# A four-layer kernel on one core: routing made during the last shared-expert tiles, product added at the head of the half

### Which function is being tuned?

```
x = x + tanh(g_xattn[0]) * adjacency(ctx_512, layernorm(x), Wq, Wk, gamma)
x = x + tanh(g_ffn[0])   * moe(layernorm(x))
x = x + tanh(g_xattn[1]) * attention(layernorm(x), ctx_512, ctx_512)
x = x + tanh(g_ffn[1])   * mxfp8_mlp(layernorm(x))
```

```
logits = x @ gate_w.T
scores = softmax(logits)
topk_w, topk_idx = top_k(scores, 2)          # 8 experts
topk_w = topk_w / sum(topk_w)
y = sum over the two of topk_w * (silu(x @ w1[e]) * (x @ w3[e])) @ w2[e]     # 512 -> 352 -> 512
shared = silu(x @ sw1) * (x @ sw3) @ sw2                                      # 512 -> 704 -> 512
out = y + shared
```

### Which lines change?

Four edits in one:

- `y_in(t - 2)` stands at the head of the half, ahead of `low` and `dve_hid`.
- The routing up to the positions is made inside the last tile. The best two are found after i = 2 (tiles 0 to 11), i = 5 (12 to 14) and i = 6 (15); the ranks stand on PE ahead of the last gate/up group; the positions stand ahead of the last half on DVE. `row_hot` is written in two parts, at another address; the product of `tile_hot` by the token number moves to POOL.
- Expert 5's chunks go through ACT at i = 2 to 6. Expert 6's first three chunks are split on ACT ahead of the last silu, as soon as the gate/up group of the last tile's first half is done; the others around and after the last half. Expert 7's first three chunks come before slot 0, the others in slots 0 and 1; PE waits for them in slot 16 only, where expert 7 can first appear.
- The quantizing units begin in slots 2 to 36 instead of 0 to 35. Exp and the four CW instructions come after the last slot.

```
             def half(u):
                 t, h, f, i = u // 2, u % 2, u // (2 * R), u % (2 * R)
+                if h == 0 and t >= 2:
+                    y_in(t - 2)
                 if u > 0:
                     low(u - 1)
...
-                    if t >= 2:
-                        y_in(t - 2)
...
 (a_scalar, last batch)
+                if i == 7:
+                    act.wait_ge(SH.hg_mm, 2 * TT - 1)
+                    fast_hi(act, 8, E - 2, range(NBUF))
                 act_sil(act, SH, HOME, h, u, pair_of(f, i))
...
-                if i >= 2:
-                    fast_hi(act, 7, LATE, (i - 2,))
+                fast_hi(act, 7, LATE, LATE_CHUNKS.get(i, ()))
+            fast_hi(act, 8, E - 2, (NBUF,))
             act_thi(act, SH, HOME, 1, 2 * TT - 1)
-            fast_hi(act, 7, LATE, (NCH - 1,))
+            fast_hi(act, 8, E - 2, range(NBUF + 1, NCH))
+            fast_hi(act, 9, E - 1, range(NBUF))
+        LATE_CHUNKS = {2: (0,), 3: (1, 2), 4: (3,), 5: (4, 5), 6: (6,)}
...
 (a_tensor)
+                    if f == B - 1 and i == 7:
+                        ranks()
                     pe_hg(SH, near(t), t % 2, E - 2 + h, pair_of(f, i))
...
 (a_vector, last batch)
+            late_lo = {3: (0,), 4: (1, 2), 5: (3,), 6: (4, 5)}
+            for i in range(2 * R - 1):
+                half(2 * t0 + i)
+                fast_lo(dve, 7, LATE, late_lo.get(i, ()))
+                if i == 2:
+                    best(range(0, t0))
+                if i == 5:
+                    best(range(t0, TT - 1))
+            best(range(TT - 1, TT))
+            select()
+            v.tensor_tensor(CW[:, :, 0], MX[:, :, 1], MX[:, :, 0], ALU.subtract).then_inc(d12_ok, 1)
+            fast_lo(dve, 7, LATE, (NCH - 1,))
+            positions()
+            half(2 * TT - 1)
             y_in(TT - 2)
+            fast_lo(dve, 8, E - 2, range(1))
+            v.tensor_tensor(tile_hot, ...).then_inc(tile_ok, 1)
+            for p in range(2):
+                dve.wait_ge(xn_st[p], 8 * TT)
+            rows_hot(0)
             low(2 * TT - 1)
+            fast_lo(dve, 8, E - 2, range(1, NBUF))
+            rows_hot(1)
+            v.nop().then_inc(hot_ok, 1)
+            fast_lo(dve, 8, E - 2, (NBUF,))
             y_in(TT - 1)
+            fast_lo(dve, 8, E - 2, range(NBUF + 1, NCH - 1))
...
 (b_gpsimd)
+            pool.wait_ge(tile_ok, 1)
+            for k in range(2):
+                half = tile_hot[:, k * TT:(k + 1) * TT, :]
+                link(nc.gpsimd.tensor_tensor(half, half, TOK..., ALU.mult))
+            nc.gpsimd.nop().then_inc(hot_ok, 1)
...
 (b_tensor)
-            pe.wait_ge(split_l, (E + 2) * NCH)
+            pe.wait_ge(split_l, (E + 1) * NCH)
...
+                if i == LAST_FROM:
+                    pe.wait_ge(split_l, (E + 2) * NCH)
...
 (slots, ACT and DVE alike)
+                if first:
+                    fast_hi(act, 9, E - 1, LAST_CHUNKS[p])
+        LAST_CHUNKS = (range(NBUF, NCH - 2), range(NCH - 2, NCH))
...
-            return [n for n in range(UNITS) if n * 3 // 4 == i]
+            return [n for n in range(UNITS) if 2 + n * 35 // 48 == i]
```

More of the change, by code:

```diff
@@ L563, in turn_rows, with ranks @@
                 pe_tx(SH, near(t), t % 2)
+            def ranks():
+                pe.wait_ge(sel_ok, 1)
+                nc.tensor.matmul(bank[0][:, 0:TT * E], LT[:, :], SEL.rearrange("p a b -> p (a b)"), start=True, stop=True)
+                for d in range(1, TT):
+                    nc.tensor.matmul(bank[0][:, d * E:TT * E], ONES[:, :],
+                                     SEL[:, 0:TT - d, :].rearrange("p a b -> p (a b)"), start=False, stop=True,
+                                     skip_group_check=True)
+                for t in range(TT):
+                    ins = nc.tensor.matmul(bank[7][:, 0:E], ONES[:, :], SEL[:, t, :], start=(t == 0), stop=(t == TT - 1))
+                ins.then_inc(rank_mm, 1)
             project(0)
@@ L844, in a_vector, with best @@
                 link(v.memset(HOME.hid[:, p, I:KI * P], 0.0))
-            for i in range(2 * R):
-                half(2 * t0 + i)
-                if i >= 3:
-                    fast_lo(dve, 7, LATE, (i - 3,))
-            y_in(TT - 2)
+            def best(tiles):
+                for t in tiles:
+                    dve.wait_ge(lg_sb, t + 1)
+                    v.max(MX[:, t, :], LG[:, t, :]).then_inc(dve_chain, 1)
+                link.n += len(tiles)
+                dve.wait_ge(dve_chain, link.n)
+                for t in tiles:
+                    v.max_index(MI[:, t, :], MX[:, t, :], LG[:, t, :]).then_inc(dve_chain, 1)
+                link.n += len(tiles)
+                dve.wait_ge(dve_chain, link.n)
@@ L1040, in b_gpsimd @@
         def b_gpsimd(pool):
+            link = Chain(pool, pool_chain)
+            link.restart()
+            pool.wait_ge(tile_ok, 1)
+            for k in range(2):
+                half = tile_hot[:, k * TT:(k + 1) * TT, :]
+                link(nc.gpsimd.tensor_tensor(half, half, TOK[:, :].unsqueeze(2).to_broadcast([P, TT, SLOTS]), ALU.mult))
+            nc.gpsimd.nop().then_inc(hot_ok, 1)
             pool.wait_ge(idx_ok, 1)
@@ L1120, in b_scalar @@
             y_out(SLOTS - 1, (SLOTS - 1) % 2, False)
+            act.wait_ge(d12_ok, 1)
+            nc.scalar.activation(CW[:, :, 1], CW[:, :, 0], ACT.Exp).then_inc(e12_ok, 1)
+        LAST_CHUNKS = (range(NBUF, NCH - 2), range(NCH - 2, NCH))
         def b_tensor(pe):
-            pe.wait_ge(sel_ok, 1)
-            nc.tensor.matmul(bank[0][:, 0:TT * E], LT[:, :], SEL.rearrange("p a b -> p (a b)"), start=True, stop=True)
-            for d in range(1, TT):
-                nc.tensor.matmul(bank[0][:, d * E:TT * E], ONES[:, :],
-                                 SEL[:, 0:TT - d, :].rearrange("p a b -> p (a b)"), start=False, stop=True,
-                                 skip_group_check=True)
-            for t in range(TT):
-                ins = nc.tensor.matmul(bank[1][:, 0:E], ONES[:, :], SEL[:, t, :], start=(t == 0), stop=(t == TT - 1))
-            ins.then_inc(rank_mm, 1)
-            pe.wait_ge(hot_ok, 1)
+            pe.wait_ge(hot_ok, 2)
             for i in range(E2 * TT):
@@ L1210, in b_vector @@
-            fast_lo(dve, 8, E - 2, range(NBUF, 2 * NBUF))
-            link(v.tensor_tensor(tile_hot, IOTA[:, 0:SLOTS].unsqueeze(1).to_broadcast([P, E2 * TT, SLOTS]),
-                                 TILE.rearrange("p a b -> p (a b)").unsqueeze(2).to_broadcast([P, E2 * TT, SLOTS]),
-                                 ALU.is_equal))
-            for k in range(2):
-                half = tile_hot[:, k * TT:(k + 1) * TT, :]
-                link(v.tensor_tensor(half, half, TOK[:, :].unsqueeze(2).to_broadcast([P, TT, SLOTS]), ALU.mult))
@@ L1256, in slot @@
                     w_first(dve, link, n)
+                if first:
+                    fast_lo(dve, 9, E - 1, LAST_CHUNKS[p])
             for i in range(SLOTS):
```

90 lines of the change are left out of this document (38 added, 52 removed).

### What did one profiled run look like?

How to read it: one execution, slowest core, us unless ns; L and a number is a source line. 1 busy time by engine, 2 the same in 40 slices (tenths; PEclk the granted TensorE clock), 3 DMA queues, 4 the chain that set the end, 5 groups by cost and what they waited for, 6 DMA issues and landing times.

```text
span 1707.4 us, 24184 instructions
## 1 busy us (share of the span) xinstructions
PE 1475.1 (86%) x8146; PEld 710.1 (42%) x8146; DVE 1207.3 (71%) x2090; ACT 749.0 (44%) x1348; POOL 552.0 (32%) x528
## 2 busy tenths in 40 slices
PE   3278787882799999469999999998999999999998
PEld 1144444451456555213333333323454444445444
DVE  6887767527699998499898898865645655565555
ACT  3564444222455545327777777782122222222221
POOL 2533322200477666486000000002323232332322
PEclk7588898996899999779999999999999999999999
DMA  4312212113355555375210203137000000000000
GB/s 152 102 51 64 64 59 68 38 38 97 130 187 184 180 188 171 114 175 119 40 24 15 50 1 56 26 50 124 0 0 0 25 0 0 25 0 0 25 12 13
DMA packets 114811, 113.79 MB, mean 67 GB/s; under 512 B 59416, under 2 KB 87320, under 8 KB 114720
## 3 DMA queue, kind: packets, MB, share of 16 engines
q1 hardware_dynamic: 106448, 89.64, 19.6%
q0 software_dynamic: 5680, 18.62, 3.8%
q10 hardware_dynamic: 2592, 4.39, 0.7%
HBM read 59.26 MB, written 31.20 MB: 53 GB/s over the span
## 4 chain that ended last, share of the span: by engine, by line
PE 67%; DVE 18%; issue 5%; ACT 3%; POOL 3%; DMA 3%; SPq 1%; DVEq 0%; POOLq 0%; ACTq 0%
PE PS L2178 18%; PE PS L957 11%; PE PS L2201 9%; PE PS L972 7%; PE PS L1617 6%; PE PS L1606 6%; PE PS L1594 5%; DVE WORK L1763 3%; PE PS L2191 2%; PE PS L947 1%; DMA WORK<-in_L_ffn_sw_dram 1%; ACT BIG L1512 1%; PE PS L1582 1%; DVE WORK L675 1%; PE PS L965 1%
## 5 line engine op out<-in xcount | busy, mean ns | idle before, releaser
L2178 PE MATMUL PS<-BIG 128*128 128x512 f16 x1536 | 341.1, 383 | 3.5 <-issue 2.1
L1763 DVE TENSOR_REDUCE WORK<-PS 128x2 f32<-128x1024 f32 x256 | 302.4, 1218 | 41.1 <-PE PS L1594 40.1
L1512 ACT ACTIVATE BIG<-PS 128x512 f32<-128x512 f32 x512 | 279.0, 596 | 91.5 <-PE PS L1606 86.3
L2178 PEld LDWEIGHTS PS<-BIG 128*128 128x128 f16 x1536 | 151.0, 98 | 185.0 <-issue 8.1
L1594 PE MATMUL PS<-BIG 128*128 128x512 f16 x512 | 186.4, 390 | 17.8 <-DVE WORK L1763 9.5
L1606 PE MATMUL PS<-BIG 128*128 128x512 f16 x512 | 194.1, 386 | 3.2 <-ACT BIG L1512 1.6
L957 PE MATMUL PS<-BIG,WORK 128*128 (+1 forms) x1128 | 180.0, 317 | 13.5 <-DVE WORK L992 11.0
L2201 PE MATMUL PS<-BIG 128*128 128x512 f16 x768 | 173.8, 379 | 1.8 <-DVE BIG L2273 1.8
L2104 ACT ACTIVATE WORK<-PS 128x512 f32<-128x512 f32 x64 | 38.1, 597 | 300.1 <-PE PS L2178 300.1
L2253 DVE SCALAR_TENSOR_TENSOR BIG<-PS,WORK 128x512 f32<-128x512 f32 x64 | 44.1, 689 | 140.0 <-ACT WORK L2104 140.0
L957 PEld LDWEIGHTS PS<-BIG,WORK 128*128 128x128 f16 x1128 | 109.3, 99 | 78.8 <-issue 21.5
(11 more groups left out here) (259 smaller groups left out, 2202.7 us busy)
## 6 DMA issues: line engine op xcount, KB each, us to landing
wdq_scratch<-WORK SPq DMA_DIRECT2D x48, 256.0 KB, 2.3
WORK<-in_L_ffn_w_dram SPq DMA_DIRECT2D x32, 352.0 KB, 3.5
y_scratch<-WORK SPq DMA_DIRECT2D x39, 256.0 KB, 2.0
BIG<-BIG SPq DMA_DIRECT2D x96, 64.0 KB, 2.3
X<-in_x_dram SPq DMA_DIRECT2D x4, 1024.0 KB, 9.2
WORK<-in_L_ffn_w_dram SPq DMA_DIRECT2D x16, 256.0 KB, 2.8
WORK<-in_L_ffn_gate_w_dram SPq DMA_DIRECT2D x16, 256.0 KB, 3.3
WORK<-in_L_ffn_up_w_dram SPq DMA_DIRECT2D x16, 256.0 KB, 3.1
```

The costliest lines, as they stand in the source:

```text
L1512: nc.scalar.activation(PB[:, tp, 2 * h + j, :], src, ACT.Exp, scale=SOFT_SCALE).then_inc(exp_ok, 1)
L1763: v.tensor_reduce(MXU[:, g % 2, c:c + 2], APAIR[h % 2], AX_X, ALU.max, negate=True).then_inc(max_ok, 1)
L2178: ins = nc.tensor.matmul(bank[b], fxT[:, p, a, k * P:(k + 1) * P], w[:, c, l, k, :], start=(i == 0), stop=(i == 3 * KD - 1))
```

### How fast was the old version?

| | |
|---|---|
| median of 3 runs | 1707.12 us (1706.31 to 1707.55) |
| the profiled execution | 1709.23 us |
| its span, first to last instruction | 1707.4 us |
| PE busy | 1475.1 us (86%) |
| DVE busy | 1207.3 us (71%) |
| ACT busy | 749.0 us (44%) |
| POOL busy | 552.0 us (32%) |
| start and batches 0 to 2 | 0 to 324 us |
| batch 3 of the shared expert | 324 to 396 us |
| routing and experts 6 and 7 | 396 to 436 us |
| 39 slots | 436 to 703 us |
| attention | 703 to 1400 us |
| last layer | 1400 to 1707 us |

### What did the forecast say?

It took PE's waits for y_in in the shared-expert stage and a chain before the routed slots as the bound. Terms 11.0 + 4.4 + 11.7 + 18.1 - 0.8 = 44.4 us gave 1663 us, range 1646 to 1680 us.

### What happened to the run time?

New time over old: 0.9726, so faster.

| | before | changed kernel |
|---|---|---|
| median | 1706.71 us (1705.91 to 1707.55, 4 runs) | 1659.95 us (1658.58 to 1661.27, 4 runs) |
| ratio | | 0.9726, 95% interval 0.9709 to 0.9743 |
| profiled execution | 1709.23 us | 1661.27 us |
| its span | 1707.4 us | 1659.4 us |
| mean granted clock | 0.934 | 0.947 |

What follows compares the result with a forecast made beforehand.

Steps and rivals of the forecast that it cites:

- The likeliest case: Whole kernel: the forecast itself, with all terms summed to 44.4 us and a median of 1663 us; chance 0.41.
- (a): Shared-expert batches 0 to 2: y_in at the head shortens seven late waits, 11.0 us, and returns clock, 4.4 us.
- (b): Shared-expert batch 3: y_in at the head removes three PE waits, 6.6 us, and returns 5.1 us of clock; 11.7 us.
- (c): Last tile's first gate/up group to first routed group: 43.6 instead of 61.7 us, 18.1 us gained.
- Port collision: Routing: POOL's multiplying of tile_hot by the token number beside DVE costs 0.5 us more.
- Rival 4: Port exclusion in full: both POOL products push DVE's chain, 2.8 instead of 0.5 us; 1665 us; chance 0.10.
- (d): Slots: 48 quantizing units in 35 slots instead of 36 mean one more 0.78 us PE wait for DVE; -0.8 us.
- (e): End of the slots: Exp and CW fall into DVE's 10.69 us wait for the gathered outputs; cost nothing.
- the one with the clock that does not come back: Rival 1: other waits keep PE at 1.2 GHz, 4.4 + 5.1 us missing; 1672.5 us; chance 0.13.
- the one with the search: Rival 2: DVE's search alone sets batches 0 to 2, 15.4 us missing; 1678 us; chance 0.08.
- The load chain: Rival 3: last silu and transposed copy wait on ACT for DMA, four loads 2 us more each; 1671 us; chance 0.14.
- The slow clock in the slots: Rival 7: PE stays at the low clock level, each slot costs 4.1 us more; 1823 us with all 39; chance 0.02.

Runs made afterwards that it cites:

- all three moves: Changed kernel with ACT's last silu earlier, row_hot and index list earlier on DVE, expert 7's first three chunks behind slot 0's tokens: 1653.36 us, ratio 0.9680.

### Why was the prediction right?

The likeliest case came true, 3 us above the median measured. By its steps:

- **(a) Batches 0 to 2**, forecast 15.4 us: 17.4 us in the traces, 15.6 or 17.1 us from the runs without it. Of the seven late waits six fell by 1.55 to 1.57 us and the first by 1.48, against the 1.57 us read from the earlier trace rows; the two at i = 0 kept the clock. These two terms are 10.8 and 4.4 us in the traces, almost as forecast; the other 2.1 us are spread over the stage. The short waits at i = 6 went too, and gave nothing, as forecast: from the product at i = 4 of batch 1 to that at i = 0 of batch 2 the lead grew by 1.5 us, what the last wait shortened by. The mechanism held. The forecast had DVE waiting for PE in the odd halves; the 43.1 us that it read are waits for ACT, and they were the slack that passed the gain on. The reason given for the clock, a wait below the longest one after which it had held, is too simple: 2.41 us went either way, and so did 1.95 us, and four times of five 3.2 us in the last tile were followed by full clock. That both places kept it in the profiled execution was in part luck.
- **(b) Batch 3**, forecast 11.7 us: 12.1 us in the traces, 13.0 us from the runs. The other searches moved under these halves cost nothing.
- **(c) Routing**, forecast 43.6 us from group to group: 44.7 us and 43.9 us. The points on the way were: third split of expert 6 at 16.8 (forecast 16.1), chunk 3 and the copy behind it on ACT at 24.4 (24.3), index list at 34.4 (34.0). The last step was wrong in kind. The forecast let expert 7's loads set the end and wrote "The gather has landed by then"; in the trace the gather's rows reach PE only at 41.3 us, the very time forecast for the third split of expert 7, which itself ended at 41.8 us. ACT then waited for PE's transposes and no longer for a load. From the index list to PE's transposes are 6.9 us that the sum never priced. The number stood because the two chains are equally long, and that was luck. The index list first alone gained nothing, the silu first, which shortens both chains a little, 2.3 to 3.1 us, and all three moves together 6.5 us.
- **Port collision**, forecast 0.5 us: 1.03 us on two copies, with POOL's products at 2.25 instead of 1.4 us. Rival 4's 2.8 us did not come: the rest of POOL's 4.51 us lay beside instructions and gaps of DVE that lost nothing. With the products on DVE the time was the same.
- **(d) Units**, forecast -0.8 us: 1.8 us in the two traces. The eleven profiles with the new slots have 264.4 to 266.3 us from the first routed group to the last output product, the two with the old ones 263.8 and 264.1, so the loss is 0.2 to 2.5 us, and it belongs to the slots and not to y_in. The forecast was one wait of 0.8 us more. In the trace there are two more behind slot 0 (15 against 13) and those under "issue" are up to 1.2 us long: 3.9 us more under "issue", 1.4 us fewer for DVE, 0.8 us won by a faster first group. The forecast's sign, no wait in the slots above 0.8 us, did not hold. Why the waits after slot 15 are longer is open.
- **(e) Exp and CW**, forecast nothing: nothing that can be seen (10.5 us before, 10.7 us after).

Of the rivals, the one with the clock that does not come back (1672.5) and the one with the search (1678) fell by the times, though the first came in part: three profiles of nine lack the clock of batches 1 and 2. The load chain (1671) was there, as a wait of 3.83 us for the silu behind ACT's copies, but ACT's copies ahead of the silu were already in the sum. The slow clock in the slots did not come: 0.99 from 390 to 656 us.

### What carries over to other kernels?

When a wait of a busy engine is only the order of instructions on a waiting one, moving one instruction to the head of its step returns the wait and often the clock behind it: 31 of the 47 us here came from a move of two lines. When a stage boundary is set by two chains of nearly equal length (here the gather and the weight loads), price both to the instruction that they meet at; cutting one alone can show nothing. And where an in-order queue holds work for much later ahead of work for now, put it into the next wait: that was worth 5 us once the other chain was short.

### What did the runs show of the hardware?

- The same wait on PE with the same work around it was followed now by the full clock, now by half of it: 2.41 us once each in one execution, 1.95 us eleven times of eighteen by the full clock over nine profiles, 3.2 us in the last tile four times of five. In batches 0 to 2 every wait of 3.5 us and more that was read was followed by the lower level.
- The gather of slot 0's rows took 5.24 us in the changed kernel and 3.79 us in the one with all three moves; loads of weight chunks of 352 KB took from 3.00 to 5.84 us in the chains shown, one of 192 KB 2.50 us. That they slow each other would explain it; it is not shown, since neither was run alone.
- A product of 624 float16 elements per row with two inputs took 0.83 us on DVE and 2.25 us on POOL beside DVE.
